# Filler matmuls on TensorE through the set-up of an attention kernel, and x loaded through two queues

### What is the reference?

```python
x = jnp.swapaxes(_gn(msa_act), -2, -3)            # 32 groups, over all of H and W
bias = (1e9 * (swapaxes(mask) - 1.0))[..., :, None, None, :]
x = _layernorm(x, ln_g, ln_b)
gate = sigmoid(x @ wg + bg)
q = (x @ wq) / sqrt(32); k = x @ wk; v = x @ wv
w = softmax(einsum('brshc,brthc->brhst', q, k) + bias)
out = (einsum('brhst,brthc->brshc', w, v) * gate) @ wo + bo
y = x_in + swapaxes(out, -2, -3)
```

### Which lines change?

`keep_busy(free, n)` issues n fp32 matmuls of 128x128 on 128 columns into a bank that is free. It is called seven times over ahead of the mask's transpose (now also behind a wait for the constants), three times after each of the six chunks of x, ten times ahead of the first group average, and once ahead of each of the twelve bias matmuls. The four fillers ahead of z stay. The second half of each third of x is issued by ScalarE instead of SyncE; the mask's load stands behind the first of them.

```diff
+        def load_x(eng, c, half):
+            eng.dma_start(x_sb[half * S:half * S + S, c * TPL:(c + 1) * TPL, :].rearrange("p t c -> p (t c)"),
+                          x_tok[0, half, :, c * TPL * C:(c + 1) * TPL * C]).then_inc(x_here[c], 16)
 
         @block.sync
         def _(sp):
             for c in range(LOADS):
-                for half in range(2):
-                    sp.dma_start(x_sb[half * S:half * S + S, c * TPL:(c + 1) * TPL, :].rearrange("p t c -> p (t c)"),
-                                 x_tok[0, half, :, c * TPL * C:(c + 1) * TPL * C]).then_inc(x_here[c], 16)
+                load_x(sp, c, 0)
...
         @block.scalar
         def _(act):
+            load_x(act, 0, 1)
             act.dma_start(mask_in[:], mask[0]).then_inc(mask_here, 16)
+            for c in range(1, LOADS):
+                load_x(act, c, 1)
             act.wait_ge(const_ready, 1)
...
         @block.tensor
         def _(pe):
 
+            def keep_busy(free, n):
+
+                for _ in range(n):
+                    nc.tensor.matmul(free[:, 0:P], ones[:], ones[:], start=True, stop=True)
+
+            pe.wait_ge(const_ready, 4)
             pe.wait_ge(ident_ready, 1)
+            keep_busy(bank[6], 7)
             pe.wait_ge(mask_here, 16)
             nc.tensor.transpose(bank[7][0:R, 0:S], mask_in[:], ident[0:S, 0:S]).then_inc(maskT_done, 1)
             for c in range(CHUNKS):
                 pe.wait_ge(x_here[c * TPC // TPL], 2 * 16)
                 for n in range(TPC // 2):
                     t = c * TPC + 2 * n
                     turn = nc.tensor.transpose(bank[c][:, n * P:n * P + P],
                                                x_sb[:, t:t + 2, :].rearrange("p t c -> p (t c)"), ident[:])
                 turn.then_inc(gn_turned, 1)
+                keep_busy(bank[6], 3)
...
             pe.wait_ge(avg_ready, 4)
+            keep_busy(bank[6], 10)
             pe.wait_ge(gn_step, 1)
             nc.tensor.matmul(bank[6][:, 0:1], group_avg[:], gn_mv[:, 0:1], start=True, stop=True).then_inc(gn_sum, 1)
...
                 if before:
                     pe.wait_ge(bias_kept, before[-1] + 1)
+                keep_busy(BIAS_BANKS[n], 1)
                 rows = bias_rows[:].rearrange("p h r s -> p (h r s)")[:, bias_columns(n)]
                 nc.tensor.matmul(BIAS_BANKS[n][:], ones_bf[:], rows,
                                  start=True, stop=True).then_inc(bias_spread, 1)
...
-            def keep_busy(free, n):
-
-                for _ in range(n):
-                    nc.tensor.matmul(free[:, 0:P], ones[:], ones[:], start=True, stop=True)
-
             fill("split", 0, 0)
             pe.wait_ge(wz_lo, 4)
             keep_busy(bank[1], 4)
```

### Where does the old version spend its time?

One profiled execution on the slowest core, in us unless ns is written; L12 is line 12 of the kernel. 1 busy time (PEld: TensorE's weight loads), 2 busy tenths in 40 slices (PEclk: granted clock), 3 DMA queues, 4 the chain that ended last, 5 costly groups with the idle time before them and its releaser, 6 DMA issues.

```text
span 221.3 us, 5778 instructions
## 1 busy us (share of the span) xinstructions
PE 200.4 (91%) x1991; PEld 153.7 (69%) x1991; DVE 178.7 (81%) x399; ACT 157.7 (71%) x278; POOL 93.8 (42%) x121
## 2 busy tenths in 40 slices
PE   0478987899999999999999999999999999999972
PEld 0464466677787777777877877877778778688662
DVE  6265638697989988898889889888998899788872
ACT  7224967869778778697697787786976977877530
POOL 8203357283492472652834924726528346000000
PEclk9999999999999999999999999999999999999998
DMA  6930000000000001000000000000000000100001
GB/s 127 210 59 0 0 0 3 1 1 3 0 4 24 3 1 27 0 23 1 0 24 0 0 24 0 0 24 0 24 0 0 24 0 0 27 1 15 13 3 47
DMA packets 3935, 3.95 MB, mean 18 GB/s; under 512 B 1569, under 2 KB 3489, under 8 KB 3921
## 3 DMA queue, kind: packets, MB, share of 16 engines
q1 hardware_dynamic: 3744, 3.64, 7.1%
q0 software_dynamic: 96, 0.10, 0.8%
q10 hardware_dynamic: 80, 0.02, 0.1%
HBM read 2.16 MB, written 1.57 MB: 17 GB/s over the span
## 4 chain that ended last, share of the span: by engine, by line
PE 65%; ACT 13%; issue 7%; DVE 7%; DMA 3%; SPq 1%; POOL 1%; ACTq 0%; DVEq 0%; POOLq 0%
PE bank L738 15%; PE bank L705 13%; PE bank L761 9%; PE bank L795 7%; ACT vdiag L416 7%; PE bank L776 6%; PE bank L748 4%; ACT probs L445 3%; DMA x_sb<-in_x 3%; PE bank L696 3%; ACT probsT L438 3%; PE bank L713 3%; PE bank L718 3%; PE bank L638 2%; DVE row_max L547 1%
## 5 line engine op out<-in xcount | busy, mean ns | idle before, releaser
L738 PE MATMUL bank<-z_sb,xdiag 128*128 128x256 f32 x192 | 51.8, 392 | 1.3 <-issue 0.9
L526 DVE TENSOR_TENSOR scored<-bank,bias_all 128x512 f32<-128x512 f32 x48 | 33.1, 691 | 11.2 <-PE bank L738 9.7
L445 ACT ACTIVATE probs<-probs 128x512 f32<-128x512 f32 x48 | 30.3, 631 | 13.4 <-DVE probs L552 13.0
L738 PEld LDWEIGHTS bank<-z_sb,xdiag 128*128 128x128 f32 x192 | 33.4, 189 | 7.5 <-ACT z_sb L410 1.3
L416 ACT ACTIVATE vdiag<-bank 64x512 f32<-64x512 f32 x48 | 28.5, 594 | 13.3 <-PE bank L713 13.0
L705 PE MATMUL bank<-xsplit,wz 128*128 128x512 f32 x96 | 35.3, 456 | 0.7 <-DVE xsplit L511 0.6
L552 DVE TENSOR_TENSOR probs<-scored,row_max 128x512 f32<-128x512 f32 x48 | 34.2, 711 | 1.7
L410 ACT ACTIVATE z_sb<-bank 128x512 f32<-128x512 f32 x48 | 28.5, 594 | 6.1 <-PE bank L705 6.1
L547 DVE TENSOR_REDUCE row_max<-scored 128x8 f32<-128x512 f32 x48 | 32.6, 679 | 0.1
L761 PE MATMUL bank<-ident,probs 128*128 128x128 f32 x192 | 29.5, 276 | 2.6 <-ACT probs L445 1.6
L438 ACT ACTIVATE probsT<-bank 128x512 f32<-128x512 f32 x48 | 28.6, 596 | 4.3 <-PE bank L761 3.2
(11 more groups left out here) (94 smaller groups left out, 294.4 us busy)
## 6 DMA issues: line engine op xcount, KB each, us to landing
x_sb<-in_x SPq DMA_DIRECT2D x6, 256.0 KB, 6.7
out_y<-x_sb SPq DMA_DIRECT2D x24, 64.0 KB, 2.0
w_in<-in_L_conv_wv SPq DMA_DIRECT2D x2, 64.0 KB, 5.6
w_in<-in_L_conv_wg SPq DMA_DIRECT2D x2, 64.0 KB, 5.8
wqk_in<-in_L_conv_wq SPq DMA_DIRECT2D x1, 64.0 KB, 6.8
wqk_in<-in_L_conv_wk SPq DMA_DIRECT2D x1, 64.0 KB, 7.2
wo_sb<-in_L_conv_wo SPq DMA_DIRECT2D x2, 32.0 KB
bias_rows<-bias_parts SPq DMA_DIRECT2D x3, 12.0 KB, 4.6
```

Source lines behind the costliest of these rows:

```text
L445: nc.scalar.activation(e, e, ACT.Exp).then_inc(probs_ready, 1)
L526: nc.vector.tensor_tensor(scored[:, k % 2, :, :, :], SCORE[:].rearrange("p (r q t) -> p r q t", r=2, q=HP), bias_all[:, :, bass.ds(j, 1), ...
L738: done = nc.tensor.matmul(SCORE[:, r * HP * S:(r + 1) * HP * S], xdiag[:, b, i, r, :], z_sb[:, b, :, c:c + S], start=True, stop=True)
```

### What were the times without the change?

| | before |
|---|---|
| median of 3 runs | 221.67 us (221.59 to 221.69) |
| span of the profiled execution | 221.3 us |
| TensorE matmul (PE) busy | 200.4 us, 91% |
| VectorE (DVE) busy | 178.7 us, 81% |
| ScalarE (ACT) busy | 157.7 us, 71% |
| GpSimd (POOL) busy | 93.8 us, 42% |

### What did the forecast say?

The prediction took TensorE to run at half speed until about 32 us, which fillers should end: -2.55 us at full speed plus 1.3 us lost up to the first average gives -1.2 us, so 220.5 us, range 218.8 to 222.9.

### What happened to the run time?

The kernel now needs 5.1% more time.

| | after | before |
|---|---|---|
| median | 232.77 us (231.70 to 234.60, 4 runs) | 221.68 us (221.59 to 221.80, 4 runs) |
| ratio | 1.0512, 95% interval 1.0466 to 1.0557 | |
| span of the profiled execution | 230.8 us | 221.3 us |
| PE busy | 215.2 us, 93% | 200.4 us, 91% |

The change makes the kernel slower by 11.1 us, 5.1%. The forecast was 220.5 us and its range ended at 222.9 us. The span (from the first to the last instruction in the trace) grew by 9.5 us between the two profiled executions, 1.6 us less than the time did. Times lie about 1.8 us above their spans, in the kernel after (232.62 us beside 230.8 us) and in other executions of the kernel before (221.78 us beside 220.0 us).

What follows compares the result with a forecast made beforehand.

Steps and rivals of the forecast that it cites:

- In the bias loop a fast filler and product take about 0.5 us: Bias loop: a filler plus a bias product at full speed takes about 0.5 us, ScalarE's pace of ten copies in 5.04 us.
- The clock stays up once fillers have raised it: Ahead of z: TensorE runs slow until about 32 us; fillers, the first seven from about 1.9 to 5.2 us, should end that.
- the strongest way to slower: After the first average the clock falls back: bias turns about 0.9 us, split some 3 us late, 222.8 us; slower overall 0.33.
- x should come 0.7 to 1.5 us earlier: Loads of x: two queues share the 4.03 us of issuing, so x arrives 0.7 to 1.5 us earlier.
- the last transposes end at 13.4 us: Transposes of x: sixteen take 2.0 us instead of 3.97, nine fillers add 2.1 us; end about 0.9 us earlier, at 13.4 us.
- The ten fillers cost 2.4 us ahead of the average: Behind the transposes of x, ten fillers take 2.4 us before the first group average.
- a loss of 1.3 us up to the average: The first group average starts at 16.8 us instead of 15.51, a loss of 1.3 us.
- A gain of 2.55 us at the high clock: At full speed: split's transposes save 0.5 us, z about 1.35, statistics products 0.5, first scores 0.2; together 2.55 us.
- the three statistics products: Group statistics ahead of z: the three products on TensorE save 0.5 us at full speed.
- the 1.35 us forecast for z: The z matmuls save about 1.35 us at full speed, where four 0.60 us ScalarE copies then bound them.

### Why was the prediction wrong?

The main cause: the filler ahead of each bias product put TensorE into the path of a loop that ScalarE had bounded. A turn took about 0.50 us, ten copies in 5.04 us, before. With the filler it took 1.26 us at the low clock (0.72 us filler, 0.54 us product), so the split started at 36.97 us although its input was ready at 29.44 us. With these twelve fillers alone taken back the kernel took 225.73 us instead of 232.77 (1.0161 times before instead of 1.0512), and its ten last products went back to 5.16 us at the same low clock, 0.50. With these fillers alone added to the kernel before it took 230.35 us, 1.0371 times before.

Point by point:

- **"In the bias loop a fast filler and product take about 0.5 us", so that the bias fillers cost nothing.** This is the step that failed. Where the loop did run at 2.4 GHz (in the kernel with four more fillers ahead of it) a turn took 0.42 + 0.32 = 0.74 us. The forecast counted ten fillers in a row at 2.4 us, 0.24 us each, and that was right (2.43 us); but between two products a filler took 0.42 us at the same clock. So the step missed 2.4 us over ten turns even at the high clock. At the low clock, where a turn took 1.26 us, the miss was 7.6 us.
- **The clock stays up once fillers have raised it.** It did rise, but only at about 13 us and not with the first seven fillers, which ended at 5.2 us (four transposes took 0.85 us at 9.81 us and at 11.95 us, and 0.44 us at 13.54 us). It fell again at 23 us, behind a stretch with PE busy 2.10 of 3.30 us. The forecast had named this fall as the strongest way to slower, with turns of 0.9 us, a split some 3 us late and 222.8 us in all. The mechanism was right and its price was not: 1.26 us a turn, ten turns, 7.6 us more than at ScalarE's pace instead of the 4 us that 0.9 us a turn gives. And with TensorE's idle time ahead of the loop filled, the fall came at 27.2 us all the same, inside the loop. The Trainium skill, page TensorE: Matmul & The Clock Gate, section HAM oscillation, tells of a kernel in which a DMA wait of several microseconds between two bursts of matmuls let the clock be throttled again. The nearest case here is the kernel with the loads as before and no bias fillers, whose clock fell about 1 us after a wait of 2.28 us for x. The fall at 23 us came without any wait of TensorE longer than 0.52 us, and the one at 27.2 us with PE busy 2.90 of 2.90 us, so these two were not of that kind.
- **"x should come 0.7 to 1.5 us earlier", the last transposes end at 13.4 us.** They ended at 16.2 us. The mask's load now stood behind 256 KB of x on ScalarE's queue and landed at 7.1 us instead of 2.9; the mask's transpose is ahead of x's in TensorE's stream, so that nothing went on before. The forecast overlooked that order. Nor did x itself come earlier: with the two queues alone the transposes of the second third waited for it until 11.12 us instead of 10.29 and the kernel took 1.0029 times before (1.0007 to 1.0050). In the changed kernel TensorE stood still from 5.2 to 7.15 us, and then six sets of transposes and fillers ran one behind the other, the first three at the low clock. An estimate: four sets at the fast pace (0.44 and 0.67 us) from 11.12 us on would have ended at about 14.9 us, so that of the miss of 2.8 us about 1.5 us go with x and 1.3 us with the slow clock. Taking the split of the loads back in the kernel without bias fillers was worth about 0.7 points, 1.5 us; through which wait is not shown, as the one profiled execution of it began the average no earlier.
- **The ten fillers cost 2.4 us ahead of the average.** Right: they took 2.43 us in the chain, and without them the average started 1.8 us earlier and the time fell by 2.1 us. But the sum counted on earlier transposes to give 0.9 us of it back, so that it had a loss of 1.3 us up to the average where 4.0 us were measured (15.51 to 19.52 us).
- **A gain of 2.55 us at the high clock.** About 0.5 us of it, forecast for the three statistics products, came but was hidden: from the average to the split's input it took 9.92 us (19.52 to 29.44) where it had taken 10.42 (15.51 to 25.93), and then the split waited behind the bias loop. The stretch from the split to the first scores went from 7.02 to 5.79 us, a gain of 1.2 us, near the 1.35 us forecast for z. The split itself still took 1.11 us and the four fillers behind it 1.91 us, as before; only z was fast, from its third instruction on, when the clock had come back at 40.1 us. The first scores took 1.10 us as before. How much of the 1.2 us is due to the fillers is open: with the two queues alone and no new filler, this stretch took 6.13 us in the profiled execution.

The sum as measured: +4.0 us up to the average, +7.0 us up to the split, -1.2 us up to the scores, -0.3 us behind them: 9.5 us of span. By the comparisons of times: about 7.8 us from the bias fillers, 2.1 us from the ten, and 1.5 us from the loads with fillers in place, beside 11.1 us in all. The three are differences of ratios, each ratio with an interval of about 0.3 to 0.4 points to either side, and the last two compare kernels that ran on different chips. So the first is clear, and the order of the other two is not. What the fillers behind the chunks and the seven ahead of the mask cost or gave was not measured by itself.

### What carries over to other kernels?

A filler on TensorE is free only where the engine would have idled for longer than the filler takes, at the low clock too. In a loop that another engine bounds at 0.50 us a turn, with a product that takes 0.54 us of the chain at 1.2 GHz, there is no such room. Price it as an instruction in series, at both clock levels, and between the neighbours that it will have: 0.24 us in a row of fillers was 0.42 us between products. And ask whether the work it is to speed up needs the clock at all: without fillers the bias loop kept ScalarE's pace, ten copies in 5.04 us, at a granted clock of 0.50. And when a load is moved to another queue, look at what already stood on that queue and who waits for it first.

### What did the runs show of the hardware that was not expected?

- A loop of one fp32 filler (two instructions) and one bf16 product with three rows of weights per turn neither raised nor held the clock: in the changed kernel 12.6 us of it (24.44 to 37.04 us) with PE busy all the time stayed at a granted 0.50, and in the kernel with four more fillers ahead of it the clock fell from 1.00 at 27.2 us in the midst of it. In the changed kernel it rose at 40.1 us, while only fp32 work (split, four fillers, z) ran from 36.97 us on. Which property of the mix matters was not tested.
- A filler costs more between bias products than in a row: 0.42 us against 0.24 us (2.43 us for ten) at the high clock, 0.72 us against 0.43 us (1.71 us for four) at the low one. At the low clock the weight loads and the idle times ahead of them fill the turn: 0.44 us idle and 0.50 us of loads for the filler, 0.22 us idle and 0.10 us of load for the product, 1.26 us together. In a row of four fillers the loads follow each other, 1.83 us for eight. So the loads in the loop stand in series with the matmuls; why is not shown.
- The granted clock reads 1.00 from 7.1 to 13 us in the changed kernel, while four transposes took 0.85 us at 9.81 us and 0.44 us at 14.65 us. Ahead of the first fall that it shows, the column did not tell the level here; the duration of a known instruction did. The Trainium skill, page TensorE: Matmul & The Clock Gate, section Seeing it yourself, warns that the clock's trace events have been seen to be unreliable on trn2; this case agrees.
- A mask of 24 KB took 5.73 us to land behind 256 KB on its queue, and 2.0 us as the first on it.
